# A graph-attention kernel on one core: first norm centred before its root is there, dots and GpSimd's work reordered around it

## The chip, the cores and the metric

The kernel runs on one core of a Trainium2 chip. The metric is the device time of one execution in microseconds (us). Five engines have their own instruction streams and meet by semaphores only: TensorE (PE; its weight loads PEld), VectorE (DVE), ScalarE (ACT), GpSimd (POOL) and SyncE (SP), which issues all DMA transfers.

## The reference, cut to what matters

A three-layer graph network over 16 graphs of 512 nodes with 256 features, and a last residual norm around it. In the kernel one graph in one layer is a "unit", so there are 48 units.

```
for l in range(3):
    si = x @ attn_w[l, :d]; sj = x @ attn_w[l, d:]                # the "dots"
    scores = leaky(si[:, :, None] + sj[:, None, :] + attn_b[l], 0.2)
    attn = softmax(where(mask, scores, -inf))
    h = layernorm(x + attn @ x, g1[l], beta1[l])                    # the "first norm"
    ff = gelu(h @ W1[l] + b1[l]) @ W2[l] + b2[l]
    x = layernorm(h + ff, g2[l], beta2[l])                          # the "second norm"
out = layernorm(x_in + x)                                           # the "third norm"
```

## The kernel before, in words

Every engine has one function, `slot(old, prev, u, v, w, n)`, called for each of 53 slots, with six consecutive units in six stages of work; the order inside a slot is written out by hand. In one slot n gets its dots, w its scores and softmax, v its attention times x and its first norm, u its two feed-forward products, prev its second norm, and old (in the last layer) its third norm. The layers are called first, second and third here; with k counting units from 0, units 0 to 15 are in the first layer, 16 to 31 in the second, 32 to 47 in the third.

The node rows of a unit are four tiles of 128 (t = 0 to 3), which make two pairs: pair 0 is t = 0, 1; pair 1 is t = 2, 3. Float32 products are made from a high and a low part of each operand (`_hi`, `_lo`), so "low half" means the remainder that VectorE or GpSimd subtracts.

**TensorE in a slot** (from L837): `turn_prob` 0 and 1 of v; then eight `hidden(u, k)` (L755, six matmuls each), with `turn_prob` 2 and 3 behind the first of them (L769; each of these waits for `pt_lo` of the pair of turns before it), `aggregate(v, t)` (L796) and `spread_sj(w)` (L779) between them; then `feed` 0, 1, 2 of u (L819, 24 matmuls each); then `turn_h(v, 0)` and `turn_h(v, 1)` (L831, eight transposes of h in all); then `feed` 3. `feed` 2 waits until pair 1 of v's h is written (L810), since pair 1 of the sum y1 lies in the accumulator that it overwrites. `turn_h(v, 0)` waits for all four tiles of h (L826). `hidden(u, 0)` of the next slot waits for the low half of the turned h, `ht_lo`.

**VectorE in a slot** (from L1018): `prob_lo` of v (L915), `residual2` and `moments` of prev, eight `hidden_lo` (L976) with other work between, `dots(w, 3)`, `scores(w)`; then `residual1(v, 1)` and `moments` of pair 1 (L939, L943); then `affine1(v, 1)` and `affine1(v, 0)`. Each `affine1` waits for the inverse root of the variance, `rstd1`, then centres two tiles (L956: subtract the mean, times g1) and scales two (L962: times rstd1, plus beta1). For pair 1 the centring reads and writes the accumulator; for pair 0 both inputs of both steps lie in SBUF. Then `h_lo(v, 0)` and `h_lo(v, 1)` (L969), which wait for ScalarE's `ht_hi`; then `dots(n, 0)` to `dots(n, 2)` (L881, L884: two instructions per tile, both inputs in SBUF); in the third layer then `moments` for the third norm of prev. `dots(n, 0)` waits for ScalarE's exponentials of w (L878).

**GpSimd in a slot** (from L536): `scale2` of prev, `add_b2(u)`, `scale_rows(prev, 0)` (L496), `rstd_of(v, pair 0)` (L456 adds epsilon, L458 is the power), `shift_rows(prev, 0)` (L503), `rstd_of(v, pair 1)`, in the first slot of a layer `weight_lo` (L439, the low half of the next W1), in the third layer `residual3(prev, 0)` (L512, two adds into the reloaded input rows), then `affine2(prev, 1)` (L496, L503), in the third layer `residual3(prev, 1)`, and last `split_x(w)` (L450, `x_lo`).

**SyncE's queue**: in a slot it loads n's x (which waits for an older unit's `x_lo`) and v's residual rows, stores and loads masks, in the third layer reloads the first input rows of prev (L361, `load_first`), and stores old or prev (a store of prev waits for all of `affine2`). It issues them in order, each behind its waits.

Of the kernel before, what the change touches and what calls it, by code (L numbers as in the profile page):

```python
# [69 lines left out]
def gnn_program(nc, x, adj, attn_w, attn_b, w1, b1, w2, b2, g1, beta1, g2, beta2, out):  # L70
    B, N, D = x.shape
    L, _, F = w1.shape
    NT = N // P
# [17 lines left out]
    with ExitStack() as ctx:  # L91
# [340 lines left out]
        def _(pool):  # L432
# [103 lines left out]
            def slot(old, prev, u, v, w, n):  # L536
                if not u and not w:

                    if prev:
                        shift_first(prev)  # L540
                        rstd_of(prev.at, 0, moments2, mv2, var2, rstd2, rstd2_set, 4)
                        scale3(old, 0)
                        scale3(old, 1)
                        rstd_of(prev.at, 1, moments2, mv2, var2, rstd2, rstd2_set, 4)
                        for pair in range(NP):
                            rstd_of(at_last(prev), pair, moments3, mv3, var3, rstd3, rstd3_set, 4)
                    return
                if old and last(old):
                    scale3(old, 0)
                if u and u.first_of_layer() and u.layer > 0:  # L550
                    weight_lo(2 * u.layer + 1)
                if w and w.layer == 0:
                    self_loops(w)
                if prev:
                    scale2(prev, 0)
                    scale2(prev, 1)
                if u:
                    add_b2(u)
                if prev:
                    scale_rows(prev, 0)  # L560
                if old and last(old):
                    scale3(old, 1)
                if v and v.is_first():
                    weight_lo(1)
                if v:
                    rstd_of(v.at, 0, moments1, mv1, var1, rstd1, rstd1_set, 4)
                if prev:
                    shift_rows(prev, 0)
                if v:
                    rstd_of(v.at, 1, moments1, mv1, var1, rstd1, rstd1_set, 4)  # L570
                if v and v.first_of_layer() and v.layer > 0:
                    weight_lo(2 * v.layer)
                if prev and last(prev):
                    residual3(prev, 0)
                if prev:
                    affine2(prev, 1)
                if prev and last(prev):
                    residual3(prev, 1)
                if w:
                    split_x(w)  # L580

            slots(slot)

# [283 lines left out]
        def _(dve):  # L867
            v_ = nc.vector

            def dots(u, t):  # L870

                if t == 0:
                    if u.first_of_layer():
                        dve.wait_ge(attn_in[u.layer], 16 if u.layer else 32)
                    dve.wait_ge(x_in[u.parity], u.loads_of_parity() * UNIT)
                    if u.has_before():
                        dve.wait_ge(spread, u.at)
                        dve.wait_ge(prob_set, u.at)  # L878
                elif t >= 2:
                    dve.wait_ge(dotted, u.at + steps(2 * t - 2, 2 * NT))  # L880
                v_.tensor_tensor_reduce(dot_junk[:, 2 * t % 4, :], x_t[:, u.parity, t, :], attn_w_bc[:, u.layer, 0, :],  # L881
                                        1.0, attn_b_bc[:, u.layer:u.layer + 1], ALU.mult, ALU.add,
                                        s_i[:, t:t + 1]).then_inc(dotted, steps(1, 2 * NT))
                v_.tensor_tensor_reduce(dot_junk[:, (2 * t + 1) % 4, :], x_t[:, u.parity, t, :], attn_w_bc[:, u.layer, 1, :],  # L884
                                        1.0, 0.0, ALU.mult, ALU.add,
                                        s_j[:, t:t + 1]).then_inc(dotted, steps(1, 2 * NT))
# [55 lines left out]
                    dve.wait_ge(signal, at + steps(4 * pair + 1 + half, 8))  # L942
                    v_.bn_aggr(mv[:, t, :], stats[:, t, :]).then_inc(signal, steps(1, 8))  # L943

            def affine1(u, pair):

                if pair == 1:
                    if u.first_of_layer():
                        dve.wait_ge(params_in[u.layer], 16 * N_PARAMS)
                    if u.has_before():  # L950
                        dve.wait_ge(h_turned, u.at)
                        dve.wait_ge(h_b2_set, u.at)
                dve.wait_ge(rstd1_set, u.at + steps(2 * pair + 2, 4))
                for n, t in enumerate((2 * pair, 2 * pair + 1)):
                    centered = y1_row(t) if pair else h[:, t, :]
                    v_.scalar_tensor_tensor(out=centered, in0=y1_row(t), scalar=mv1[:, t, 0:1],  # L956
                                            in1=g1_bc[:, u.layer, :], op0=ALU.subtract, op1=ALU.mult)\
                        .then_inc(centered1, steps(1, NT))
                for n, t in enumerate((2 * pair, 2 * pair + 1)):
                    centered = y1_row(t) if pair else h[:, t, :]  # L960
                    dve.wait_ge(centered1, u.at + steps(3 + n if pair == 0 else 1 + n, NT))
                    v_.scalar_tensor_tensor(out=h[:, t, :], in0=centered, scalar=rstd1[:, t:t + 1],  # L962
                                            in1=beta1_bc[:, u.layer, :], op0=ALU.mult, op1=ALU.add)\
                        .then_inc(h_set, steps(1, NT))
# [53 lines left out]
            def slot(old, prev, u, v, w, n):  # L1018
                if prev and final(prev):
                    moments(at_last(old), 1, y3_set, x_first_row(old), stats3, mv3, moments3)  # L1020
                    residual2(prev, 0)
                    moments(prev.at, 0, y2_set, y2_row, stats2, mv2, moments2)
                    third_sum(prev, 0)
                    residual2(prev, 1)
                    moments(prev.at, 1, y2_set, y2_row, stats2, mv2, moments2)
                    dve.wait_ge(normed3, at_last(prev))
                    moments(at_last(prev), 0, y3_set, x_first_row(prev), stats3, mv3, moments3)
                    third_sum(prev, 1)
                    moments(at_last(prev), 1, y3_set, x_first_row(prev), stats3, mv3, moments3)
                    third_norm(prev, 0)  # L1030
                    third_norm(prev, 1)
                if not u and not w and not n:
                    return
                if v:
                    prob_lo(v, 0)
                    prob_lo(v, 1)
                if prev:
                    residual2(prev, 0)
                    moments(prev.at, 0, y2_set, y2_row, stats2, mv2, moments2)
                if v:  # L1040
                    prob_lo(v, 2)
                    prob_lo(v, 3)
                for k in range(FT):
                    if u:
                        hidden_lo(u, k)
                    if prev and k == 0:
                        residual2(prev, 1)
                        moments(prev.at, 1, y2_set, y2_row, stats2, mv2, moments2)
                    if w and k == 1:
                        dots(w, NT - 1)  # L1050
                    if u and old and last(old) and k == 2:
                        moments(at_last(old), 1, y3_set, x_first_row(old), stats3, mv3, moments3)
                    if v and k == 3:
                        reciprocals(v)
                        residual1(v, 0)
                        moments(v.at, 0, y1_set, y1_row, stats1, mv1, moments1)
                    if w and k == 3:
                        scores(w, 0)
                        scores(w, 1)
                    if w and k == 4:  # L1060
                        scores(w, 2)
                        scores(w, 3)
                        shifts(w)
                if v:
                    residual1(v, 1)
                    moments(v.at, 1, y1_set, y1_row, stats1, mv1, moments1)
                if w and w.is_first():
                    split_first_weights()
                if v:
                    affine1(v, 1)  # L1070
                    affine1(v, 0)
                if v:
                    h_lo(v, 0)
                    h_lo(v, 1)
                if n:
                    for t in range(NT - 1):
                        dots(n, t)
                if prev and last(prev):
                    moments(at_last(prev), 0, y3_set, x_first_row(prev), stats3, mv3, moments3)

# [24 lines left out]
```

## Time and profile before

| what | us |
|---|---|
| runs of the kernel before: median of 3 (lowest to highest) | 1641.86 (1641.09 to 1645.78) |
| the profiled execution | 1643.32 |
| its span, first to last instruction | 1641.5 |
| TensorE busy in the span | 1541.5 |
| VectorE busy | 1379.7 |
| ScalarE busy | 1233.7 |
| GpSimd busy | 963.1 |

The rows come from the profiled execution; its time lies 1.46 us above the median. A row of a timeline has its start and its length in us from the span's start, the engine, the line, the operation, what it writes and reads, and in brackets the engine's idle time before it and what ended that; x2 means two instructions in a row, whose length is that of both. A row of busy times has the stretch, its length, the busy time (and count) of PE, PEld, DVE, ACT and POOL, TensorE's granted clock as a share of full speed (PEclk), the DMA engines' mean busy share and GB/s.

### The profile page before, as it was taken

Reading aid. Unit: us, or ns where it says so; the run is one execution under the profiler, and the core shown is the slowest. Engines: PE = TensorE matmul, PEld = TensorE weight load, DVE = VectorE, ACT = ScalarE, POOL = GpSimd, SP = SyncE. Lnnn points to the kernel's source line nnn. Section 1 sums busy time; section 2 is a strip of 40 time slices with the busy share of each in tenths; the row PEclk is TensorE's granted clock in tenths of the full one; section 3 lists DMA queues with packets and bytes.
Section 4 is the critical chain, followed back from the end, with each engine's and each line's share of the span. In section 5 each row is a group of like instructions: output and inputs, shape, how many; then the busy total and the mean of one; then the engine's idle time right before and its main releaser. Section 6 shows DMA issues by size and latency. Waiting matters only on the chain.

```text
span 1641.5 us, 34697 instructions
## 1 busy us (share of the span) xinstructions
PE 1541.5 (94%) x10560; PEld 1407.8 (86%) x10560; DVE 1379.7 (84%) x3646; ACT 1233.7 (75%) x2095; POOL 963.1 (59%) x1457
## 2 busy tenths in 40 slices
PE   3899999999999999999999999999999999999996
PEld 3788988898889888898888888888888888888895
DVE  5688888888888888888888888888888998898975
ACT  5678877887787777777777777777787788778863
POOL 3356565656465655554555455555666676767676
PEclk9899999999999999999999999999999999999998
DMA  7523222322221231112111211221222212221221
GB/s 228 161 78 116 79 102 92 111 83 101 94 91 65 78 117 53 63 67 78 53 65 65 78 53 65 76 93 53 69 87 78 78 65 94 76 90 65 65 65 52
DMA packets 72939, 137.12 MB, mean 84 GB/s; under 512 B 7216, under 2 KB 44976, under 8 KB 72752
## 3 DMA queue, kind: packets, MB, share of 16 engines
q1 hardware_dynamic: 72752, 134.90, 24.1%
q8 instruction: 84, 1.38, 0.3%
q14 instruction: 103, 0.84, 0.2%
HBM read 101.33 MB, written 33.55 MB: 82 GB/s over the span
## 4 chain that ended last, share of the span: by engine, by line
PE 33%; DVE 31%; issue 22%; ACT 7%; POOL 3%; DMA 2%; DVEq 1%; SPq 0%; ACTq 0%; POOLq 0%
PE ps_hid L755 13%; PE ps_acc L819 8%; DVE score L897 5%; PE ps_turn L769 5%; DVE hid_lo L976 5%; PE ps_acc L796 4%; DVE h L962 4%; PE ps_turn L831 3%; ACT hid L661 3%; DVE stats L939 2%; ACT hid_hi L668 2%; DVE mv L943 2%; DVE h L956 2%; POOL rstd L458 2%; DVE ps_acc L956 1%
## 5 line engine op out<-in xcount | busy, mean ns | idle before, releaser
L819 PE MATMUL ps_acc<-w_hi,hid_hi 128*128 128x256 f32 x1536 | 439.9, 286 | 3.0 <-DVE hid_lo L976 2.0
L819 PE MATMUL ps_acc<-w_hi,hid_lo 128*128 128x256 f32 x1536 | 434.7, 283 | 0.0
L819 PE MATMUL ps_acc<-w_lo,hid_hi 128*128 128x256 f32 x1536 | 432.3, 281 | 0.0
L456 POOL TENSOR_TENSOR var<-mv,eps_t 128x2 f32<-128x2 f32 x224 | 59.6, 266 | 573.0 <-DVE mv L943 572.9
L661 ACT ACTIVATE hid<-ps_hid,b_col 128x512 f32<-128x512 f32 x384 | 261.6, 681 | 118.9 <-PE ps_hid L755 118.9
L976 DVE TENSOR_TENSOR hid_lo<-hid,hid_hi 128x512 fp32r<-128x512 f32 x384 | 276.7, 740 | 48.3 <-ACT hid_hi L668 47.6
L755 PE MATMUL ps_hid<-ht_hi,w_hi 128*128 128x512 f32 x768 | 315.9, 411 | 0.0
L755 PE MATMUL ps_hid<-ht_hi,w_lo 128*128 128x512 f32 x768 | 304.6, 397 | 0.0
L755 PE MATMUL ps_hid<-ht_lo,w_hi 128*128 128x512 f32 x768 | 304.5, 396 | 0.0
L819 PEld LDWEIGHTS ps_acc<-w_hi,hid_hi 128*128 128x128 f32 x1536 | 290.2, 189 | 5.1 <-DVE hid_lo L976 2.6
L819 PEld LDWEIGHTS ps_acc<-w_lo,hid_hi 128*128 128x128 f32 x1536 | 292.4, 190 | 0.0
L819 PEld LDWEIGHTS ps_acc<-w_hi,hid_lo 128*128 128x128 f32 x1536 | 288.7, 188 | 0.0
L668 ACT ACTIVATE hid_hi<-hid 128x512 fp32r<-128x512 f32 x384 | 243.0, 633 | 31.8 <-ACT hid L661 1.1
L796 PE MATMUL ps_acc<-x_hi,pt_hi 128*128 128x256 f32 x768 | 215.9, 281 | 1.5 <-DVE pt_lo L915 1.5
L796 PE MATMUL ps_acc<-x_lo,pt_hi 128*128 128x256 f32 x768 | 215.3, 280 | 0.0
L796 PE MATMUL ps_acc<-x_hi,pt_lo 128*128 128x256 f32 x768 | 215.3, 280 | 0.0
L458 POOL TENSOR_TENSOR rstd<-var,neg_half 128x2 f32<-128x2 f32 x224 | 168.7, 753 | 32.4 <-POOL var L456 0.4
L755 PEld LDWEIGHTS ps_hid<-ht_hi,w_lo 128*128 128x128 f32 x768 | 144.8, 188 | 34.7
L755 PEld LDWEIGHTS ps_hid<-ht_lo,w_hi 128*128 128x128 f32 x768 | 145.4, 189 | 26.6
L755 PEld LDWEIGHTS ps_hid<-ht_hi,w_hi 128*128 128x128 f32 x768 | 145.0, 189 | 26.8 <-ACT hid L661 0.2
L647 ACT ACTIVATE ht_hi<-ps_turn 128x512 fp32r<-128x512 f32 x96 | 52.4, 596 | 146.3 <-PE ps_turn L831 146.3
L485 POOL TENSOR_TENSOR h_b<-h,b_bc 128x256 f32<-128x256 f32 x192 | 157.5, 849 | 0.4 <-issue 0.4
(74 smaller groups left out, 3397.0 us busy)
## 6 DMA issues: line engine op xcount, KB each, us to landing
adj_t<-in_adj SPq DMA_DIRECT2D x16, 1024.0 KB, 6.5
x_mid<-x_new SPq DMA_DIRECT2D x32, 512.0 KB, 2.6
x_t<-x_mid SPq DMA_DIRECT2D x32, 512.0 KB, 3.6
no_edge<-masks SPq DMA_DIRECT2D x32, 512.0 KB, 3.3
x_res<-x_mid SPq DMA_DIRECT2D x32, 512.0 KB, 4.5
x_t<-in_x SPq DMA_DIRECT2D x16, 512.0 KB, 4.1
masks<-no_edge SPq DMA_DIRECT2D x16, 512.0 KB, 3.1
x_res<-in_x SPq DMA_DIRECT2D x16, 512.0 KB, 5.1
```

What stands on the lines that cost most here:

```text
L456: tt(var[:, s], mv[:, s, 1], eps_t[:, s], ALU.add).then_inc(signal, steps(1, of))
L458: tt(rstd[:, s], var[:, s], neg_half[:, s], ALU.pow).then_inc(signal, steps(1, of))
L485: tt(h_b2[:, t, :], h[:, t, :], b2_bc[:, u.layer, :], ALU.add).then_inc(h_b2_set, steps(1, NT))
L661: nc.scalar.activation(hid[:, k % G_RING, :], ps_hid[k % F1_BANKS][:, :], ACT.Gelu, bias=b1_col[:, u.layer, k:k + 1]).then_inc(hid_set, st ...
L668: nc.scalar.activation(hid_hi[:, k, :], hid[:, k % G_RING, :], ACT.Copy)\
L755: mm = nc.tensor.matmul(ps_hid[k % F1_BANKS][:, :], w[:, d, cols], ht[:, d, :], start=(n == 0), stop=(n == len(terms) - 1))
L769: mm = nc.tensor.transpose(ps_turn[jt % 2][:, it * P:(it + 1) * P], score[:, it, jt * P:(jt + 1) * P], ident[:, :])
L796: mm = nc.tensor.matmul(ps_acc[pair][:, half * D:(half + 1) * D], p[:, jt, cols], xs[:, jt, :], start=(n == 0), stop=(n == len(terms) - 1))
L819: mm = nc.tensor.matmul(ps_acc[pair][:, half * D:(half + 1) * D], g[:, k, cols], w[:, k, :], start=(n == 0), stop=(n == len(terms) - 1))
L897: v_.tensor_tensor_reduce(score[:, t, :], ps_sj[:, :], no_edge[:, t, :], 1.0, LOWEST, ALU.subtract, ALU.max, row_max[:, t:t + 1])\
L962: v_.scalar_tensor_tensor(out=h[:, t, :], in0=centered, scalar=rstd1[:, t:t + 1], in1=beta1_bc[:, u.layer, :], op0=ALU.mult, op1=ALU.add)\
L976: v_.tensor_tensor(hid_lo[:, k, :], hid[:, k % G_RING, :], hid_hi[:, k, :], ALU.subtract)\
```

## The change

On VectorE, `affine1` is cut in two. `center1(v, 1)` and `center1(v, 0)` wait only for VectorE's own moments; `scale1(v, 1)` and `scale1(v, 0)` follow and wait for `rstd1`. Then come `dots(n, 0)` and `dots(n, 1)`, then both `h_lo`, then `dots(n, 2)`. `dots(n, 0)` now waits for ScalarE's leaky step of w instead of its exponentials.

On GpSimd, behind `rstd_of(v, 1)` and `weight_lo`, a wait is added until n's first four dots (two tiles) are done; `split_x(w)` stands right behind that wait, ahead of `affine2(prev, 1)`. In the third layer `residual3(prev, 0)` moves ahead of `rstd_of(v, 1)`.

```diff
                 if prev:
                     shift_rows(prev, 0)
+                if prev and last(prev):
+                    residual3(prev, 0)
                 if v:
                     rstd_of(v.at, 1, moments1, mv1, var1, rstd1, rstd1_set, 4)
                 if v and v.first_of_layer() and v.layer > 0:
                     weight_lo(2 * v.layer)
-                if prev and last(prev):
-                    residual3(prev, 0)
+                if v and n:
+                    pool.wait_ge(dotted, n.at + steps(4, 2 * NT))
+                if w:
+                    split_x(w)
                 if prev:
                     affine2(prev, 1)
                 if prev and last(prev):
                     residual3(prev, 1)
-                if w:
-                    split_x(w)
...
                         dve.wait_ge(spread, u.at)
-                        dve.wait_ge(prob_set, u.at)
+                        dve.wait_ge(leaked, u.at)
...
-            def affine1(u, pair):
+            def center1(u, pair):
...
-                dve.wait_ge(rstd1_set, u.at + steps(2 * pair + 2, 4))
-                for n, t in enumerate((2 * pair, 2 * pair + 1)):
+                for half in range(2):
+                    dve.wait_ge(moments1, u.at + steps(4 * pair + 3 + half, 8))
+                for t in (2 * pair, 2 * pair + 1):
                     centered = y1_row(t) if pair else h[:, t, :]
                     v_.scalar_tensor_tensor(out=centered, in0=y1_row(t), scalar=mv1[:, t, 0:1],
                                             in1=g1_bc[:, u.layer, :], op0=ALU.subtract, op1=ALU.mult)\
                         .then_inc(centered1, steps(1, NT))
+
+            def scale1(u, pair):
+
+                dve.wait_ge(rstd1_set, u.at + steps(2 * pair + 2, 4))
                 for n, t in enumerate((2 * pair, 2 * pair + 1)):
...
                 if v:
-                    affine1(v, 1)
-                    affine1(v, 0)
+                    center1(v, 1)
+                    center1(v, 0)
+                    scale1(v, 1)
+                    scale1(v, 0)
+                if n:
+                    dots(n, 0)
+                    dots(n, 1)
                 if v:
                     h_lo(v, 0)
                     h_lo(v, 1)
                 if n:
-                    for t in range(NT - 1):
-                        dots(n, t)
+                    dots(n, 2)
```

## Rows read from the trace of the kernel before

**Rows 1.** The page's first part: busy time, share of the span, instructions.

```profile
PE 1541.5 (94%) x10560; PEld 1407.8 (86%) x10560; DVE 1379.7 (84%) x3646; ACT 1233.7 (75%) x2095; POOL 963.1 (59%) x1457
```

**Rows 2.** TensorE's waits in 0:80, 80:545, 580:1090, 1090:1140, 1140:1570 (total, times, longest).

```profile
PE ps_turn L831 <- DVE h L962: 9.0, 1, 9.0
...
PE ps_turn L831 <- DVE h L962: 16.0, 14, 1.3
...
PE ps_turn L831 <- DVE h L962: 13.7, 15, 1.1
...
PE ps_turn L831 <- DVE h L962: 2.9, 2, 2.1
...
PE ps_turn L769 <- DVE pt_lo L915: 13.2, 12, 1.1
PE ps_acc L819 <- DVE h L962: 0.9, 3, 0.5
```

**Rows 3.** TensorE's timeline at three turns of h, the third without a wait.

```profile
505.59 0.28 PE L819 MATMUL ps_acc<-w_hi,hid_lo 128*128 128x256 f32 x1
506.95 1.09 PE L831 MATMUL ps_turn<-ident,h 128*128 128x128 f32 x8 [1.09 <-DVE h L962]
...
1133.78 0.98 PE L831 MATMUL ps_turn<-ident,h 128*128 128x128 f32 x7 [0.84 <-DVE h L962]
...
1165.37 0.82 PE L831 MATMUL ps_turn<-ident,h 128*128 128x128 f32 x6
```

**Rows 4.** Timelines of VectorE and GpSimd in the slot of the turn at 506.95.

```profile
500.84 0.89 DVE L956 SCALAR_TENSOR_TENSOR ps_acc<-ps_acc,mv,g_bc 128x256 f32<-128x256 f32 x2 [1.32 <-POOL rstd L458]
...
502.41 1.56 DVE L956 SCALAR_TENSOR_TENSOR h<-y,mv,g_bc 128x256 f32<-128x256 f32 x2
503.90 3.00 DVE L962 SCALAR_TENSOR_TENSOR h<-h,rstd,beta_bc 128x256 f32<-128x256 f32 x2
508.43 1.29 DVE L969 TENSOR_TENSOR ht_lo<-ps_turn,ht_hi 128x512 fp32r<-128x512 f32 x2 [1.53 <-ACT ht_hi L647]
...
503.65 2.56 POOL L450 TENSOR_TENSOR x_lo<-x_t,x_hi 128x1024 fp32r<-128x1024 f32 x1
```

**Rows 5.** Lines L956 and L881 over the span: duration ns, least, median, most.

```profile
L956 DVE SCALAR_TENSOR_TENSOR h<-y,mv,g_bc x96: 656/947/3164, 43.4 to 1594.7; 128x256 f32<-128x256 f32 x96
...
L881 DVE CUSTOM_DVE_ANT_0 dot_junk<-x_t,attn_w_bc,attn_b_bc x192: 471/478/1184, 8.7 to 1546.2; 128x256 bf16<-128x256 f32 x192
```

**Rows 6.** VectorE's timeline in the first slot.

```profile
41.84 0.88 DVE L956 SCALAR_TENSOR_TENSOR ps_acc<-ps_acc,mv,g_bc 128x256 f32<-128x256 f32 x2 [1.31 <-POOL rstd L458]
...
44.82 1.26 DVE L962 SCALAR_TENSOR_TENSOR h<-h,rstd,beta_bc 128x256 f32<-128x256 f32 x2
```

**Rows 7.** Timelines in a slot with weight_lo; then a stretch's busy times and PEclk.

```profile
565.93 0.88 DVE L956 SCALAR_TENSOR_TENSOR ps_acc<-ps_acc,mv,g_bc 128x256 f32<-128x256 f32 x2 [1.31 <-POOL rstd L458]
...
565.76 4.62 POOL L439 TENSOR_TENSOR w_lo<-w_stage,w_hi 128x2048 fp32r<-128x2048 f32 x1
...
568.21 0.28 PE L819 MATMUL ps_acc<-w_hi,hid_hi 128*128 128x256 f32 x1
...
573.33 0.47 PE L831 MATMUL ps_turn<-ident,h 128*128 128x128 f32 x1 [2.09 <-DVE h L962]
...
573.30:576.60 3.30, 3.27 (x16) 3.27 (x17) 1.20 (x2) 1.78 (x3) 2.88 (x2) 0.50 0.40 161
```

**Rows 8.** Third layer: timelines of VectorE, SyncE, GpSimd; landing times of L361's transfers.

```profile
1305.67 1.29 DVE L915 TENSOR_TENSOR pt_lo<-ps_turn,pt_hi 128x512 fp32r<-128x512 f32 x2
...
1327.46 0.88 DVE L956 SCALAR_TENSOR_TENSOR ps_acc<-ps_acc,mv,g_bc 128x256 f32<-128x256 f32 x2 [1.31 <-POOL rstd L458]
...
1321.33 0.43 SPq L361 DMA_DIRECT2D adj_t<-in_x  x1
...
1327.30 1.44 POOL L512 TENSOR_TENSOR adj_t<-x_new,adj_t 128x256 f32<-128x256 f32 x2
...
DMA to landing us min/median/max: 3.8/4.6/5.7
```

## The prediction, made before the changed kernel ran

> **What bounds the kernel now.** I read the page's busy shares first: TensorE is busy 94% of the span, no other engine more than 84% [rows 1], so a saving counts only where TensorE stops. The waits of TensorE, asked stretch by stretch, then say where: over the first and second layer it stops once per slot, before the turn of h, for VectorE's last scaled tile (14 times 1.1 us, then 15 times 0.9, and 2.9 in two slots around the third layer's begin); in the third layer it stops instead before the second pair of probability turns, for `pt_lo` (12 times 1.1), and three times at `feed` 2 [rows 2]. TensorE's timeline shows what one stop costs: the last feed matmul starts at 505.59, the next would start 0.12 later, the turn starts at 506.95 with 1.09 us called idle; so a stop costs its idle time and about 0.16 more. A period that has no stop before its second turn, 1133.78 to 1165.37, lasts 31.59 us [rows 3]. That is TensorE's own work, the floor of a period.
>
> Below, T0 is the end of the last moments instruction on VectorE: the start of the first centring less the idle time in its row. In the ordinary slot T0 = 500.84 - 1.32 = 499.52 [rows 4].
>
> **What the change does on VectorE, ordinary slot.** Before: 1.32 us of waiting for the root, then pair 1 centred, scaled, pair 0 centred in 1.56 and scaled in 3.00, done at 506.90 = T0 + 7.4. Two tiles in the accumulator take 0.89; the same two steps on SBUF data take 1.56 and 3.00 because GpSimd works beside them: the 3.00 begin at 503.90 and can't end before `x_lo`, begun at 503.65, ends at 506.21 [rows 4]. The longest centring of one tile is 3.16 us, the longest dot 1.18 against a median of 0.48 [rows 5]: an instruction of VectorE with two SBUF inputs waits until the GpSimd instruction that came first is done. After: four pairs of about 0.89, begun some 0.1 behind T0, with the root ready at T0 + 1.3, before it is wanted at T0 + 1.9. GpSimd stands still for the dots. So pair 1 is done at T0 + 2.8, all of h at T0 + 3.7, two tiles' dots (four of at most 0.48) at T0 + 5.6. TensorE wants h at 505.71 = T0 + 6.2. The stop is gone with 2.5 us to spare. What is late next: `feed` 2 wants pair 1 at T0 + 3.3 (a feed is 2.87 long: from 568.21 to 573.33 less the stop's 2.09 and 0.16 [rows 7]), and gets it at T0 + 2.8; `h_lo` comes 1.48 behind the turn [rows 3, 4], at T0 + 7.7, when the dots are done. The one tile of dots left behind `h_lo` meets `affine2` and can wait twice for a GpSimd instruction of some 0.8; it gives back at most 1.6 us where two tiles (1.9) have been taken away, so `pt_lo` is no later. Price: 30 ordinary turns in rows 2 (14 + 15, and the one of 0.84 at 1133.78) are 16.0 + 13.7 + 0.8 = 30.5 us idle, with 30 x 0.16 = 4.8 on top: **-35.3**.
>
> **First slot.** h is done at 44.82 + 1.26 = 46.08, and T0 = 41.84 - 1.31 = 40.53 [rows 6]. After: T0 + 3.7 = 44.2, and the 9.0 us stop [rows 2] shrinks by **-2.0**.
>
> **The two slots with `weight_lo`** (before the turn at 573.33 and one between 1090 and 1140, whose longest stop is also 2.1 us [rows 2]). T0 = 565.93 - 1.31 = 564.62; `weight_lo` is asked for at 565.76 = T0 + 1.1, behind the root, and takes 4.62 [rows 7]. At that time VectorE is in the first of the two centrings of pair 0 (T0 + 1.0 to 1.4), and the second comes behind `weight_lo`: it waits for all of it, to T0 + 6.0, and is done at 6.4. Pair 1 is then scaled only at T0 + 7.2 = 571.8, while `feed` 2 started at 568.21 before. That new stop of 3.5 us takes the place of the 2.09 + 0.16: +1.3 each, **+2.6**. If the two instructions merely shared the port, the second centring would take 2 us (half of the pair's time there) and the stop would be about 1: -1.2 each. I take the first, for the row of 3.16 [rows 5]. The clock: behind the 2.09 us stop, 573.3 to 576.6 ran at a granted 0.50, 1.2 GHz, where full speed is 2.4 [rows 7]; half of 3.3 us is lost. The new stop is longer, and may cost that in both slots; at between 0 and 1.7 more, I take **+1.0**.
>
> The Trainium skill, "SBUF — State Buffer", section "Who interferes with whom", says that a VectorE instruction with two SBUF inputs and a GpSimd instruction that reads SBUF exclude each other, and that the one issued first holds the port for its whole instruction. By it these two slots come out at +2.6, by sharing at -2.4; the rows of 3.16 and 3.00 agree with the rule, which speaks against the change here.
>
> **Third layer.** Here VectorE itself closes the loop: `pt_lo`, moments, scores, norm, turn, dots, third moments, `pt_lo`. Two things move on it. First, `residual3(prev, 0)` now stands ahead of the root of pair 1, and it needs the reloaded input rows. Their transfer is issued at 1321.33 and a transfer of that line lands after 3.8 to 5.7 us, 4.6 at the median [rows 8]: 1325.9, or T0 - 0.2 with T0 = 1327.46 - 1.31 = 1326.15. GpSimd then adds for 1.44 [rows 8], and needs the 1.3 of T0 to root: the root comes at about T0 + 2.5 instead of 1.3 (bounds 1.7 to 3.5 by the landing times). Pair 1 is done at 2.5 + 0.89 = T0 + 3.4, against 1.31 + 2 x 0.89 = 3.1 before: with `feed` 2 already waiting now and then [rows 2], 0.4 us is lost (0 to 1.3). The stop at the turn, 0.25 with its surplus, goes. Second, `pt_lo` of pair 0 at 1305.67 [rows 8] came behind three tiles of dots, now behind one. That one may wait for `affine2` twice, so of two tiles' 1.5 to 1.9 us and the 0.7 that the first dot now waits for `x_lo` (1.18 - 0.48 [rows 5]), 0.7 to all of the stop of 1.1 + 0.16 comes off; I take 0.85. Net per slot 0.85 + 0.25 - 0.4 = 0.7, 12 slots: **-8.4**.
>
> **Costs taken at nothing.** `x_lo`, which pays for `aggregate` in the next slot, ends near T0 + 8.1, 10 us ahead of it. The store of prev on SyncE moves some 7 us later, behind `affine2`, and the loads of x and residual rows queue behind it; they are wanted in the next slot's later half. Without that slack, each us of lateness would be a us of the period. The wait for the leaky step frees the dots from the exponentials, which would otherwise end after T0 + 3.7. The self-loops of the first layer start later, in time in which GpSimd idled for moments.
>
> **Sum**: -35.3 - 2.0 + 2.6 + 1.0 - 8.4 = -42.1. The profiled execution took 1643.32, so it would take 1601.2; the median stands 1.46 lower: 1641.86 - 42.1 = 1599.8.
>
> **The rivals.**
> 1. *TensorE's work is all that is left.* The landing comes in time, the dots meet nothing, and the centring gets ahead of `weight_lo`. For it: the period of 31.59 exists. Third layer: 12 x (1.1 + 0.16 + 0.25) + 0.9 = 19 instead of 8.4; `weight_lo` slots: -4.5 and the slow clock's -1.7 instead of +3.6. 1599.8 - 10.6 - 9.8 = 1579. Against: the landing times and the 3.16.
> 2. *The third layer gives its gain back.* Transfers at the late end (5.7) put the root at T0 + 3.5, a loss of 1.3 per slot instead of 0.4, and the last tile of dots keeps `pt_lo` at its 0.7: net -0.35 per slot, so 12 x 1.05 = 12.6 dearer: 1612.
> 3. *Nothing is gained*: h comes earlier, but another input of the turn or of `hidden` holds TensorE up to the same time. 1641. Against: the wait row names only h, and the turn's other condition, `pt_lo`, is half a slot old.
> 4. *Slower.* Pair 1's scaling now stands behind pair 0's centring. If in every slot a GpSimd instruction as long as `x_lo` (2.56) held that centring, pair 1 would be done at 0.1 + 0.89 + 2.56 + 0.89 + 0.4 = T0 + 4.8, a stop of 1.5 at `feed` 2 in place of 1.25 at the turn: 44 x 0.25 = 11, 1653. It decides from a hold of 2.3 us. Against: between the root and the dots GpSimd has nothing as long but `weight_lo`, in two slots.
>
> **How the numbers follow.** Forecast 0.46, rival 1 0.26, rival 2 0.18, rival 3 0.06, rival 4 0.04. The time is that of the likeliest. The range goes from rival 1's 1579 to just past rival 2's 1612: 1579 to 1613; what it leaves out is rivals 3 and 4. A difference under 0.3% (5 us) can't be told from none by a measurement of this kernel. Faster: the first three, 0.90; same 0.06; slower 0.04.
>
> **What would show it.** Right: no row of TensorE waiting at L831 for h in the ordinary slots, a period of 31.6 there; a wait at L819 for h of some 3 us in the two `weight_lo` slots behind a centring of nearly 5 us; in the third layer, GpSimd's first add (L512) waiting for the transfer of L361, the root later than T0 + 2, and small waits at `feed` 2 and at `pt_lo`. Wrong: a new row among TensorE's waits in the first two layers, dots of over 1 us ahead of `h_lo`, or third-layer periods under 32 us (rival 1) or at 33.3 (rival 2).

## The result, and the profile after

| kernel | median us (lowest to highest) | profiled execution | span |
|---|---|---|---|
| before, beside it | 1641.47 (1640.70 to 1645.78) | 1643.32 | 1641.5 |
| after | 1603.56 (1602.53 to 1606.18) | 1606.18 | 1604.4 |

The ratio is 0.9766, 95% interval 0.9754 to 0.9778: faster by 2.3%. The forecast was 1599.8, and 1601.2 for the profiled execution, which is the slowest of the four here. Line numbers after the change: `feed` is L821, `turn_h` L833, `turn_prob` L771, the dots L883 and L886, the centring L959, the scaling L969, `h_lo` L976; SyncE's and GpSimd's lines up to L512 are as before.

First the page's busy times of the changed kernel. Against [rows 1], TensorE's work is the same within 0.4% and its share is up from 94% to 96%; VectorE is busy 74 us less, with the same number of instructions: they are held less.

```profile
PE 1536.2 (96%) x10560; PEld 1412.1 (88%) x10560; DVE 1305.7 (81%) x3646; ACT 1231.2 (77%) x2095; POOL 953.2 (59%) x1457
```

TensorE's waits after the change, over the span and then in 1110:1550 alone (total us, times, longest):

```profile
PE ps_acc L821 <- DVE h L969: 18.3, 15, 3.2
...
PE ps_turn L833 <- DVE h L969: 7.0, 1, 7.0
PE ps_turn L771 <- DVE pt_lo L917: 4.3, 3, 2.1
...
PE ps_acc L821 <- DVE h L969: 11.9, 13, 2.4
```

Where 30 ordinary turns stopped for h [rows 2], one turn is left in the whole kernel, the first (7.0). The twelve stops at `pt_lo` in the third layer have gone too. In their place `feed` 2 stops 15 times: twice for 3.2 us in the two slots with `weight_lo`, 13 times in the third layer.

The ordinary slot, timelines of TensorE, VectorE and GpSimd:

```profile
486.02 1.03 PE L833 MATMUL ps_turn<-ident,h 128*128 128x128 f32 x8
...
517.56 1.03 PE L833 MATMUL ps_turn<-ident,h 128*128 128x128 f32 x8
...
479.46 0.37 DVE L945 BATCH_NORM_AGGREGATE mv<-stats 128x2 f32<-128x6 f32 x2
479.96 0.88 DVE L959 SCALAR_TENSOR_TENSOR ps_acc<-ps_acc,mv,g_bc 128x256 f32<-128x256 f32 x2
480.76 0.87 DVE L959 SCALAR_TENSOR_TENSOR h<-y,mv,g_bc 128x256 f32<-128x256 f32 x2
481.55 0.87 DVE L969 SCALAR_TENSOR_TENSOR h<-ps_acc,rstd,beta_bc 128x256 f32<-128x256 f32 x2
482.33 0.87 DVE L969 SCALAR_TENSOR_TENSOR h<-h,rstd,beta_bc 128x256 f32<-128x256 f32 x2
483.12 0.48 DVE L883 CUSTOM_DVE_ANT_0 dot_junk<-x_t,attn_w_bc,attn_b_bc 128x256 bf16<-128x256 f32 x1
...
487.43 1.29 DVE L976 TENSOR_TENSOR ht_lo<-ps_turn,ht_hi 128x512 fp32r<-128x512 f32 x2 [2.73 <-ACT ht_hi L649]
488.64 0.94 DVE L883 CUSTOM_DVE_ANT_0 dot_junk<-x_t,attn_w_bc,attn_b_bc 128x256 bf16<-128x256 f32 x1
...
480.31 0.70 POOL L458 TENSOR_TENSOR rstd<-var,neg_half 128x2 f32<-128x2 f32 x1
...
484.84 2.37 POOL L450 TENSOR_TENSOR x_lo<-x_t,x_hi 128x1024 fp32r<-128x1024 f32 x1 [3.82 <-DVE s_j L886]
```

The four pairs of [rows 4] that took 0.89, 0.89, 1.56 and 3.00 with 1.32 of waiting ahead now take 0.88, 0.87, 0.87 and 0.87 in a row; h is done at 483.20 = T0 + 3.4, 2.8 us ahead of the turn, and VectorE idles 2.73 before `h_lo`. The two turns are 31.54 apart. The dot behind `h_lo` takes 0.94 instead of 0.48: the one tile left there does meet GpSimd's second `affine2`, as foreseen, and TensorE does not stop for it.

Where the time went, by the starts of the turns of h in TensorE's timeline of the two executions (turns counted from 0; the forecast is the prediction's terms put into these stretches, each stop at the end of its own):

| stretch | before us | after us | change | forecast |
|---|---|---|---|---|
| start to turn 0 | 46.14 | 43.88 | -2.26 | -2.0 |
| turn 0 to 15 | 493.35 | 473.68 | -19.67 | -18.2 |
| turn 15 to 17, with `weight_lo` | 69.30 | 70.57 | +1.27 | +0.8 |
| turn 17 to 31 | 457.27 | 441.79 | -15.48 | -15.1 |
| turn 31 to 33, with `weight_lo` | 67.72 | 70.36 | +2.64 | +0.8 |
| turn 33 to 45, third layer | 399.01 | 395.31 | -3.70 | -8.4 |
| turn 45 to the end | 108.71 | 108.81 | +0.10 | 0 |
| sum | | | -37.1 | -42.1 |

(In the two `weight_lo` stretches the forecast is 1.3 + 0.5 for the slot, less 1.0 for the stop at the ordinary turn that each also holds.) Two places are short: the slots with `weight_lo` by 2.3 us, the third layer by 4.7.

**A slot with `weight_lo`**, timelines of VectorE, GpSimd and TensorE, then busy times of two stretches behind the stop (PEclk is the third number from the right):

```profile
542.26 0.37 DVE L945 BATCH_NORM_AGGREGATE mv<-stats 128x2 f32<-128x6 f32 x2
...
543.56 5.19 DVE L959 SCALAR_TENSOR_TENSOR h<-y,mv,g_bc 128x256 f32<-128x256 f32 x2
548.67 0.86 DVE L969 SCALAR_TENSOR_TENSOR h<-ps_acc,rstd,beta_bc 128x256 f32<-128x256 f32 x2
...
543.78 4.68 POOL L439 TENSOR_TENSOR w_lo<-w_stage,w_hi 128x2048 fp32r<-128x2048 f32 x1
...
549.59 0.58 PE L821 MATMUL ps_acc<-w_hi,hid_hi 128*128 128x256 f32 x1 [3.21 <-DVE h L969]
...
554.88 1.41 PE L833 MATMUL ps_turn<-ident,h 128*128 128x128 f32 x8
```

```profile
549.00:552.00 3.00, 2.41 (x11) 2.41 (x12) 2.83 (x12) 0.48 (x2) 0.04 (x1) 0.50 0.00 0
552.00:555.50 3.50, 3.50 (x18) 3.50 (x18) 0.00 (x0) 0.00 (x0) 3.50 (x3) 0.50 0.00 0
...
1325.00:1332.00 7.00, 5.68 (x35) 5.69 (x36) 3.17 (x12) 2.35 (x8) 3.61 (x4) 0.76 0.02 7
```

The pair of centrings takes 5.19 instead of 0.87, since its second half waits for the whole 4.68 of `weight_lo`. TensorE stops 3.21 us, and then runs at 0.50 (1.2 GHz, where 2.4 is full) until the turn. The period into 554.88 is 37.32: 31.54, the stop, 0.16, and 2.4 for the clock. The other such slot is the same (37.30, stop 3.20). The length of the slow stretch is not fixed: experiment 1 has the same stop with a shorter one.

**The third layer**, timelines of one slot, and the landing times of L361's transfers:

```profile
1322.44 1.86 POOL L512 TENSOR_TENSOR adj_t<-x_new,adj_t 128x256 f32<-128x256 f32 x2 [3.32 <-DMA adj_t<-in_x]
...
1324.60 0.70 POOL L458 TENSOR_TENSOR rstd<-var,neg_half 128x2 f32<-128x2 f32 x1
...
1325.38 0.88 DVE L969 SCALAR_TENSOR_TENSOR h<-ps_acc,rstd,beta_bc 128x256 f32<-128x256 f32 x2 [1.68 <-issue]
...
1316.60 0.42 SPq L361 DMA_DIRECT2D adj_t<-in_x  x1
...
1326.32 0.39 PE L821 MATMUL ps_acc<-w_hi,hid_hi 128*128 128x256 f32 x1 [1.75 <-DVE h L969]
```

```profile
POOL adj_t L512: 32.3, 12
...
DMA to landing us min/median/max: 3.8/4.5/5.9
```

GpSimd stands 3.32 us for the reloaded rows, adds, and only then takes the root, at T0 + 3.9 here (T0 = 1321.42). Twelve such waits add up to 32.3 us on GpSimd. Behind this stop the stretch 1325:1332 ran at a mean of 0.76 (the last row of the busy times above).

The thirteenth stop has another cause. Timelines of VectorE, GpSimd and TensorE in that slot (T0 = 1521.29):

```profile
1522.21 3.00 DVE L959 SCALAR_TENSOR_TENSOR h<-y,mv,g_bc 128x256 f32<-128x256 f32 x2
...
1522.44 2.50 POOL L450 TENSOR_TENSOR x_lo<-x_t,x_hi 128x1024 fp32r<-128x1024 f32 x1
...
1526.06 0.39 PE L821 MATMUL ps_acc<-w_hi,hid_hi 128*128 128x256 f32 x1 [1.63 <-DVE h L969]
```

It is the one slot that has a w but no n. The new wait stands under `if v and n`, so here nothing holds `x_lo` back: it begins behind the root, the second centring of pair 0 waits for all of it, and pair 1 is scaled only at T0 + 4.7. That is what rival 4 assumed for every slot (T0 + 4.8, a stop of 1.5); it happened in one. The period of that slot, 33.45, was 33.36 before, so it shows nowhere in the table.

### The profile page after: what moved, and what is told of

Same layout as the page of the kernel before. It is cut to its first block and busy times, and to the rows that moved or that the text cites. A ratio compares the mean times of both kernels' runs of the same rounds, so it can differ in the third digit from the quotient of the medians.

```text
span 1604.4 us, 34700 instructions
## 1 busy us (share of the span) xinstructions
PE 1536.2 (96%) x10560; PEld 1412.1 (88%) x10560; DVE 1305.7 (81%) x3646; ACT 1231.2 (77%) x2095; POOL 953.2 (59%) x1457
## 5 line engine op out<-in xcount | busy, mean ns | idle before, releaser
L821 PE MATMUL ps_acc<-w_hi,hid_hi 128*128 128x256 f32 x1536 | 443.1, 288 | 20.3 <-DVE h L969 18.3
L821 PE MATMUL ps_acc<-w_hi,hid_lo 128*128 128x256 f32 x1536 | 437.7, 285 | 0.0
L821 PE MATMUL ps_acc<-w_lo,hid_hi 128*128 128x256 f32 x1536 | 434.3, 283 | 0.0
L821 PEld LDWEIGHTS ps_acc<-w_hi,hid_hi 128*128 128x128 f32 x1536 | 292.3, 190 | 24.2 <-DVE h L969 21.5
L821 PEld LDWEIGHTS ps_acc<-w_lo,hid_hi 128*128 128x128 f32 x1536 | 295.4, 192 | 0.0
L821 PEld LDWEIGHTS ps_acc<-w_hi,hid_lo 128*128 128x128 f32 x1536 | 291.1, 190 | 0.0
L450 POOL TENSOR_TENSOR x_lo<-x_t,x_hi 128x1024 fp32r<-128x1024 f32 x48 | 115.8, 2413 | 174.8 <-DVE s_j L886 118.0
L976 DVE TENSOR_TENSOR ht_lo<-ps_turn,ht_hi 128x512 fp32r<-128x512 f32 x96 | 62.1, 686 | 134.4 <-ACT ht_hi L649 134.2
```

The lines of the kernel that those rows point to most:

```text
L450: tt(x_lo[:, :, :], x_t[:, u.parity], x_hi[:, :, :], ALU.subtract).then_inc(x_lo_set, UNIT)
L821: mm = nc.tensor.matmul(ps_acc[pair][:, half * D:(half + 1) * D], g[:, k, cols], w[:, k, :], start=(n == 0), stop=(n == len(terms) - 1))
L976: v_.tensor_tensor(ht_lo[:, :, cols], ps_turn[pair][:, :].rearrange("p (k n) -> p k n", k=DT), ht_hi[:, :, cols], ALU.subtract).then_inc(h ...
```

## Experiments

Each is timed against the kernel before on the same chip; the ratio is to that. Diffs are against the changed kernel unless said.

**1. The transfer earlier in the third layer.** SyncE's reload of the input rows is moved to the head of its slot.

```diff
+                if prev and last(prev):
+                    load_first(prev)
...
-                if prev and last(prev):
-                    load_first(prev)
```

> The changed kernel with the reload of the first input rows (L361) issued at the head of SyncE's slot instead of behind the mask load. Theory: in the third layer feed 2 waits because the root of pair 1 stands behind residual3, which stands behind that transfer; in the changed kernel's profile GpSimd waits 32 us for it in 12 slots, and TensorE 11.9 us at feed 2, with 2 slots run partly at half clock behind the stop. Then all of this goes: third-layer periods near 31.7 us, 1588 to 1593 against 1603.6. Rival: VectorE's own work closes the loop in the third layer, and the transfer only stands in front of it; then feed 2 or pt_lo waits as long, and the time stays within 4 us of 1603.6.

Measured 1589.07 (1589.03 to 1590.89), ratio 0.9680 [0.9667, 0.9693]. TensorE's waits in 1110:1560 of this kernel:

```profile
PE ps_acc L821 <- DVE h L969: 2.3, 2, 1.6
```

Two stops where there were 13; turns 33 to 45 take 380.1 us instead of 395.3, 31.7 a slot. The theory held: what the third layer had lost stood behind the transfer. Of the two stops left, the one of 1.6 is the thirteenth above.

The two slots with `weight_lo` still stop for 3.2 us in this kernel. Busy times of two stretches behind the first of these stops (PEclk third from the right):

```profile
550.30:553.30 3.00, 3.00 (x14) 3.00 (x15) 2.24 (x10) 0.00 (x0) 0.63 (x1) 0.50 0.00 0
553.30:554.60 1.30, 1.30 (x12) 1.30 (x12) 0.00 (x0) 0.00 (x0) 1.30 (x1) 0.96 0.00 0
```

Full speed is back here after some 3 us, and the periods are 36.37 and 36.49, where the profile of the changed kernel has 37.32 and 37.30.

**2. The same wait taken away from the other side.** `residual3(prev, 0)` goes back behind the root of pair 1; the transfer stays where it is.

```diff
-                if prev and last(prev):
-                    residual3(prev, 0)
                 if v:
                     rstd_of(v.at, 1, moments1, mv1, var1, rstd1, rstd1_set, 4)
...
+                if prev and last(prev):
+                    residual3(prev, 0)
                 if v and n:
                     pool.wait_ge(dotted, n.at + steps(4, 2 * NT))
```

> The change, with one of its moves undone: in the third layer residual3(prev, 0), the two adds that need the reloaded rows, stands behind the root of pair 1 again, just ahead of the wait for the dots. Theory (the third layer's stops at feed 2 come from the root standing behind adds that wait for the transfer): the root of pair 1 is there 1.3 us behind the moments again whatever the transfer does; an add of 0.74 can still hold the second centring of pair 0, so pair 1 is scaled at most 0.7 later than with the rows there early. The row of GpSimd's add waiting for the transfer no longer stands ahead of a root, TensorE's stops at feed 2 in the third layer fall from 13 to a few of under 1 us, periods there are 31.6 to 32.3: 1588 to 1594 us. Rival (the adds cost the same wherever they stand, since they then hold the centring, the scaling and the first dots by turns, and pt_lo comes late): a new stop at pt_lo or at the turn takes the place of those at feed 2, periods stay at 32.5 to 33.3, 1598 to 1604.

Measured 1590.55 (1590.26 to 1592.53), ratio 0.9687 [0.9674, 0.9700]. TensorE's waits in 1110:1560:

```profile
PE ps_acc L821 <- DVE h L969: 0.9, 2, 0.6
PE ps_turn L833 <- DVE h L969: 0.2, 1, 0.2
```

The theory held, to 1.5 us of what the earlier transfer gave. The root is there at T0 + 1.2, the scaling starts at T0 + 2.2 (the adds now hold the second centring), and that is soon enough. Turns 33 to 45 take 382.5. So moving these two adds ahead of the root, one step of the change, cost it 13 us.

**3. `weight_lo` in eight instructions**, at its old place. Each subtracts 256 columns instead of one subtracting 2048.

```diff
-                tt(lo[:, :, :], staged(n), hi[:, :, :], ALU.subtract).then_inc(w_lo_set, 1)
+                for m, (i, c) in enumerate(pieces):
+                    cols = slice(c * width, (c + 1) * width)
+                    done = tt(lo[:, i, cols], staged(n)[:, i, cols], hi[:, i, cols], ALU.subtract)
```

> The changed kernel with weight_lo, in its old place and amount, written as eight instructions of 256 columns instead of one of 2048. Theory: GpSimd holds the read port for one instruction, not for its work; each centring, scaling and dot then waits at most for one piece of some 0.6 us, pair 1 is scaled about 1 us later than in an ordinary slot, and the stop of 3.2 us at feed 2 falls under 0.5 us in both slots: periods of 32 us or less in place of 37.3, 1591 to 1596 against 1603.6. Rival: the two engines share the port by bytes, so that the work of 4.6 us costs VectorE the same however it is cut: 1601 to 1605.

Measured 1595.49 (1592.24 to 1597.65), ratio 0.9714 [0.9700, 0.9728]. Its timelines of VectorE and GpSimd in the same slot:

```profile
543.30 1.36 DVE L966 SCALAR_TENSOR_TENSOR h<-y,mv,g_bc 128x256 f32<-128x256 f32 x2
...
543.53 6.82 POOL L444 TENSOR_TENSOR w_lo<-w_stage,w_hi 128x256 fp32r<-128x256 f32 x8
```

The centrings take 1.36 instead of 5.19. The same bytes move, and GpSimd even needs longer for them (6.82 against 4.68), but VectorE gets in between two pieces. The stop of 3.2 and the half clock behind it are gone: turns 15 to 17 take 64.7 us instead of 70.6, turns 31 to 33 the same. By sharing of the port by bytes, the pair would not have become so much shorter when the same work was cut up: it is held by the instruction.

**4. `weight_lo` behind the wait for the dots**, in one piece.

```diff
-                if v and v.first_of_layer() and v.layer > 0:
-                    weight_lo(2 * v.layer)
                 if v and n:
                     pool.wait_ge(dotted, n.at + steps(4, 2 * NT))
+                if v and v.first_of_layer() and v.layer > 0:
+                    weight_lo(2 * v.layer)
```

> The changed kernel with weight_lo moved behind GpSimd's wait for the two tiles' dots. Theory: the stop of 3.2 us at feed 2 in two slots, and the half clock behind it, come from weight_lo holding the read port over the second centring of pair 0 and all that follows it; a low half begun behind the dots still comes before hidden of the new layer wants it. Then both periods of 37.3 us go to about 31.6: 1591 to 1594 against 1603.6, a centring pair of 0.9 instead of 5.2 us. Rival: the low half of the weights is late either way and TensorE stops at the first hidden instead, by 2 us or more in each of the two slots: 1598 to 1604.

Measured 1597.34 (1596.08 to 1599.93), ratio 0.9727 [0.9714, 0.9740]: the stop at `feed` 2 went, but less was gained than expected. Timelines of VectorE and GpSimd further on in this kernel, then TensorE's waits in 500:600:

```profile
559.29 3.14 DVE L983 TENSOR_TENSOR hid_lo<-hid,hid_hi 128x512 fp32r<-128x512 f32 x1
...
557.25 4.63 POOL L439 TENSOR_TENSOR w_lo<-adj_t,w_hi 128x2048 fp32r<-128x2048 f32 x1
```

```profile
PE ps_sj L781 <- DVE s_j L886: 1.2, 1, 1.2
```

GpSimd's work slides back until the other `weight_lo`, of the next W2 at the head of the next slot, falls on a `hid_lo` of VectorE; the last dots come late, and TensorE stops 1.2 us at `spread_sj`. Moving one long GpSimd instruction put another one beside VectorE. Turns 15 to 17 take 65.8 us, 1.1 more than in 3; the medians of 3 and 4 themselves are not told apart, as their intervals overlap.

**5. Splitting and the early transfer together**: the diffs of 1 and 3.

> The reload at the head of SyncE's slot and weight_lo in eight pieces together, in the changed kernel. Theory: two separate causes, so the savings add: early_reload took 14.5 us off the changed kernel, the pieces take 8 to 12: 1577 to 1582, close to TensorE's own work (48 periods of 31.54 are 1514, and the filling and draining some 65). Rival: one of the two only hides the other, or VectorE runs out of slack: 1584 or more.

Measured 1579.18 (1579.04 to 1579.42), ratio 0.9616 [0.9604, 0.9629]: the savings add (24.4 us off the changed kernel, where 1 and 3 took off 14.5 and 8.1). The row of TensorE's waits for h at `feed` in its whole span:

```profile
PE ps_acc L828 <- DVE h L976: 2.1, 2, 1.6
```

**6. The centring alone**: the kernel before, with only `affine1` cut into `center1` and `scale1`; dots, their wait and GpSimd as before.

```diff
-                    affine1(v, 1)
-                    affine1(v, 0)
+                    center1(v, 1)
+                    center1(v, 0)
+                    scale1(v, 1)
+                    scale1(v, 0)
```

> The centring ahead of the root alone: dots behind h_lo and GpSimd in the old order. Theory: with the 1.3 us of waiting for the root gone, h is done some 5.3 us behind the moments and TensorE wants it at 6.2, so in the first two layers all stops at the turn go (35 us) without the rest of the change; in the third layer pt_lo stays about as late as before; the two slots with weight_lo stop at feed 2 as in the changed kernel: 1606 to 1614. Rival: the gain in the first two layers needs GpSimd out of the way too: stops of 0.5 us or more are left at the turn, 1620 to 1640.

Measured 1612.09 (1611.76 to 1613.38), ratio 0.9816 [0.9803, 0.9830]. From turn 1 on, periods in the first and second layer, apart from the slots with `weight_lo` and the one behind each, are 31.52 to 31.59, with single ones of 31.70, 31.76 and 32.43. TensorE's waits in 1110:1560:

```profile
PE ps_turn L769 <- DVE pt_lo L915: 15.1, 12, 1.6
PE ps_acc L819 <- DVE h L967: 1.1, 3, 0.6
```

So 30 of the 38 us come from this cut alone, and the stops at `pt_lo` in the third layer stay. What removes those, 7 and 2 show.

**7. VectorE's part alone** (the centring and the new order of the dots; GpSimd as before).

```diff
-                if v and n:
-                    pool.wait_ge(dotted, n.at + steps(4, 2 * NT))
-                if w:
-                    split_x(w)
...
                 if prev and last(prev):
                     residual3(prev, 1)
+                if w:
+                    split_x(w)
```

(and `residual3(prev, 0)` back as in 2.)

> VectorE's edits alone (centring first, two tiles' dots ahead of h_lo), GpSimd in the old order, with no wait for the dots. Theory: the pacing is needed for the dots in front, as x_lo and affine2 now fall on the scalings and the dots and each instruction with two SBUF inputs waits for one of GpSimd's; h_lo then comes late and turn_prob or hidden of the next slot stops. First layer some 1.9 us a slot behind h_lo, second near its floor, third layer 2 us or more at pt_lo: 1625 to 1650. Rival: the pacing is idle decoration, h has 2.5 us to spare anyway: 1600 to 1606, or faster since the root isn't behind the transfer.

Measured 1603.98 (1603.40 to 1604.38), ratio 0.9765 [0.9752, 0.9779]: as fast as the whole change. My theory fell: the time is the rival's. TensorE's wait at `pt_lo` in 1110:1560, then timelines of VectorE and GpSimd in an ordinary slot of this kernel (T0 = 486.57):

```profile
PE ps_turn L769 <- DVE pt_lo L915: 5.7, 11, 0.8
```

```profile
489.56 1.74 DVE L967 SCALAR_TENSOR_TENSOR h<-h,rstd,beta_bc 128x256 f32<-128x256 f32 x2
491.23 2.60 DVE L881 CUSTOM_DVE_ANT_0 dot_junk<-x_t,attn_w_bc,attn_b_bc 128x256 bf16<-128x256 f32 x1
...
494.86 1.28 DVE L974 TENSOR_TENSOR ht_lo<-ps_turn,ht_hi 128x512 fp32r<-128x512 f32 x2
...
490.98 2.56 POOL L450 TENSOR_TENSOR x_lo<-x_t,x_hi 128x1024 fp32r<-128x1024 f32 x1
```

The collisions are there: the scaling takes 1.74, and the first dot waits behind `x_lo` for 2.1 us. But h is done at T0 + 4.7 where T0 + 6.2 would do, and `h_lo` begins without VectorE having idled. GpSimd's pacing buys slack that the ordinary slot does not need.

But the rival's reason, that the pacing is idle, does not hold. This kernel and that of experiment 2 differ only in the pacing (the wait and the place of `x_lo`): 1603.98 against 1590.55, intervals of the ratio well apart, so the pacing is worth some 13 us. By the starts of the turns, 4.8 of it come before turn 1 (at 81.65 here, at 76.86 there) and 7.8 in the third layer (turns 33 to 45 in 390.3 against 382.5). There the order of the dots alone leaves 5.7 us of the 15.1 at `pt_lo` that 6 shows, and with the pacing there is none. The whole change is no faster than VectorE's part only because its other step on GpSimd, `residual3(prev, 0)` ahead of the root, takes 13 us back (2).

**8. GpSimd's part alone** (the wait, `x_lo` and `residual3` moved; VectorE as before).

```diff
-                    center1(v, 1)
-                    center1(v, 0)
-                    scale1(v, 1)
-                    scale1(v, 0)
-                if n:
-                    dots(n, 0)
-                    dots(n, 1)
+                    affine1(v, 1)
+                    affine1(v, 0)
...
-                    dots(n, 2)
+                    for t in range(NT - 1):
+                        dots(n, t)
```

> GpSimd's edits alone: x_lo and the second affine behind the wait for two tiles' dots, residual3 ahead of the root; VectorE in the old order, so those dots come behind h_lo. Theory: the turn's stop goes too, as nothing of GpSimd falls on the scalings (h done some 4.9 us behind the moments, wanted at 6.2), but x_lo now starts just as the third tile's dots are due and holds the read port over one of them for 2.4 us, so pt_lo comes about 1.8 us late in every slot of the first two layers, in place of the turn's 1.3, and about 2.8 late in the third, on top of 1 us at feed 2: slower than before, 1655 to 1690. Rival: removing GpSimd from the scalings is the gain of this change, whoever orders it: 1605 to 1620 as with the centring alone.

Measured 1736.38 (1730.77 to 1739.93), ratio 1.0562 [1.0541, 1.0583]: slower, and by more than expected. TensorE's waits, then timelines of VectorE, GpSimd and TensorE in one slot:

```profile
PE ps_turn L771 <- DVE pt_lo L917: 89.0, 47, 2.6
```

```profile
488.81 2.60 DVE L886 CUSTOM_DVE_ANT_0 dot_junk<-x_t,attn_w_bc 128x256 bf16<-128x256 f32 x1
...
491.34 1.28 DVE L917 TENSOR_TENSOR pt_lo<-ps_turn,pt_hi 128x512 fp32r<-128x512 f32 x2
...
488.62 2.50 POOL L450 TENSOR_TENSOR x_lo<-x_t,x_hi 128x1024 fp32r<-128x1024 f32 x1 [9.17 <-issue]
...
492.08 1.25 PE L771 MATMUL ps_turn<-ident,score 128*128 128x128 f32 x8 [1.61 <-DVE pt_lo L917]
```

With the dots still behind `h_lo`, the wait for the first four releases `x_lo` onto the last of them, and `pt_lo` is behind it: a stop in every slot. The turn of h, for its part, has no row among the waits in 80:545, and h is done at T0 + 4.6 (T0 = 478.27): either half of the change removes that stop. In the third layer this kernel also stops at `feed` 2 (25.3 us in 17 stops over the span), and periods there reach 40 us; how much of the excess over the forecast is the slow clock was not taken apart. The pacing is good only with the dots ahead of `h_lo`.

**9. The dots' wait back on the exponentials.**

```diff
-                        dve.wait_ge(leaked, u.at)
+                        dve.wait_ge(prob_set, u.at)
```

> The changed kernel with the dots waiting again for ScalarE's exponentials instead of its leaky step. Theory: the exponentials end about 4.7 us behind the moments in the first two layers and 5.3 in the third, the dots then end by 7, still ahead of h_lo at 7.7: no change in the first two layers, less than 3 us in the third: 1602 to 1608. Rival: the freed wait is needed for the dots to fit ahead of h_lo: h_lo 1 us late or more in each slot, 1620 and up.

Measured 1605.51 (1603.69 to 1606.56), ratio 0.9775 [0.9761, 0.9789]: no difference that the intervals tell apart.

## Why the prediction was right, and where it was not

**The ordinary slots and the first: right in size.** Their stops at the turn are gone, the period is 31.52 to 31.57 but for one of 31.76 (forecast 31.6). The sum had 1.18 per stop; the 28 periods that ended in one gave 34.3 in all, 1.23 each. The first slot gave 2.26 for 2.0, and the period behind it 0.82 more, which no term foresaw. What was only half right is the reason: I held that GpSimd had to stand still for it. The centring alone does it (6), so does VectorE's part with all collisions left in (7), and so does GpSimd's part (8, at another price).

**The slots with `weight_lo`: mechanism right, the clock term too small for the profiled execution.** The second centring waited for all of `weight_lo`, pair 1 was scaled at T0 + 6.9 (forecast 7.2), the stop was 3.2 (3.5). The Trainium skill, "SBUF — State Buffer", section "Who interferes with whom", says that the instruction issued first keeps the shared port for its whole length; the traces agree (5.19 beside 4.68; 1.36 once the 4.68 is in eight pieces). The term that missed is "I take +1.0" for the clock. In the profiled execution both slots ran at half speed behind their stops, 2.4 us each, where before only one of the two had lost 1.7 [rows 7]: 4.8 - 1.7 = +3.1. The stops were 0.3 shorter each, and the two slots that follow took 33.25 and 33.06, 0.45 and 0.27 above 31.54 and their stop at `pt_lo` of 1.1 + 0.16. That is outside the bounds of 0 to 1.7. But this execution is 2.6 us above the median of the changed kernel, and it seems to be unlucky just here: in the kernels of 1, 2, 6, 7 and 9, which have the same stop of 3.2, these periods are 36.17 to 36.50, so the clock took 1.3 to 1.6 of each. Two of those less 1.7 are +0.9 to +1.5, within the bounds. The median run left no trace, so for it this is inferred.

**The third layer: the step at `feed` 2 failed.** The delay at the turn (0.25 in the sum; it has no row in [rows 2], but the turn at 1198.45, say, starts 0.38 behind the last feed matmul where 0.12 is usual) went as forecast, and `pt_lo` gave all of its 1.26 instead of 0.85. But "0.4 us is lost" at `feed` 2 was worked out for the median landing, and for a usual slot it is about right: nine of the twelve stops are 0.23 to 0.78, 0.47 in the mean. In the other three the rows landed 1.0 to 1.3 us behind T0 (the forecast's latest was T0 + 0.9), the adds took 1.6 to 1.9 instead of 1.44 beside the centrings, the root came at T0 + 3.9, beyond the bound of 3.5, and TensorE stopped 1.75, 1.92 and 2.37. All twelve stops together are 10.2 us, 0.85 each. Behind two of the three the clock fell as well: their periods, 35.07 and 35.45, hold 1.6 and 1.4 us beyond stop and floor. Net, 0.3 us per slot came off, not 0.7. A stop grows with each lateness but never falls below nothing, so the median of its cause understated its mean. Experiments 1 and 2 show that the transfer and the order of the adds are the cause: 14.5 and 13.0 us came back. In experiment 1 turns 33 to 45 alone gave 15.2, which the 10.2 of stops, 12 x 0.16 and the 3.0 of slow clock add up to. That the forecast came as near as it did is in part luck: in the profiled execution `pt_lo` gave 4.9 us more than its term and the ordinary stretches 2.1 more, against 10.3 more lost at `feed` 2 with its clock and 2.3 in the slots with `weight_lo`.

**The rest.** `x_lo`, the later store and the later loads cost nothing, as assumed: no row of TensorE's waits names them, but for `x_lo` in the one slot without n, which rival 4's "against" had overlooked. The wait for the leaky step was said to free the dots; it made no measurable difference (9). Rival 1's time, 1579, is where experiment 5 arrives, by the two mends that its conditions name: the rows in time, and the centring not held by `weight_lo`. Its terms come near too: the third layer gives 19.5 (19 in the rival), the two stretches with `weight_lo` 7.6 (8.2). Its third condition, dots that meet nothing, was not needed. Rival 2's condition, late landings, came true in three slots of twelve; its other one, a late `pt_lo`, did not.

## What to carry to other kernels

Before moving a short step ahead of another on one in-order engine, ask what it waits for: here two adds of 0.74 us carried a transfer's wait onto the root, and took back 13 of 51 us. Undo the parts of a change singly and in pairs: set against the whole change the pacing looked idle, since it hid behind those two adds. Price a stop by the spread of what causes it, not by the middle, and take the bound of the clock term from more than one slow stretch. Where a long GpSimd instruction holds VectorE's, moving it can put another in the way; cut up, the eight pieces were slower in themselves, and the kernel was faster.

## What the runs showed of the hardware

Two things I had not expected. The root's power on GpSimd (480.31 to 481.01, two columns) lies beside the centring with two SBUF inputs that starts at 480.76, and that pair takes 0.87, no more than the pair on the accumulator (0.88): so short an instruction did not hold it measurably. The clock did not follow the length of a stop. In the third layer it fell behind 1.75 and 2.37, but behind a 1.92 the stretch 1194:1200 ran at 1.00. In the kernel before, of two stops of 2.1, it fell behind the one (0.50 in 573.3:576.6 [rows 7]) and not behind the other (1.00 in 1099.8:1106). And behind the same stop of 3.2 it stayed at half for 6 us in the changed kernel (549.6:555.6) and for 3 in experiment 1. What decides it is not shown by these runs.
